# Laying the scan's 128 partitions out as 32 channels by 4 states

**Profiler page.** The page is one execution under the profiler, slowest core; times in us unless marked ns, Lnnn a source line. Parts: engine busy times, 40 slices in busy tenths (PEclk is TensorE's granted clock), DMA queues, the critical chain, the costliest instruction groups (busy, mean ns, idle before and its releaser), DMA issues. The chain is left out here.

```text
span 1188.7 us, 14281 instructions
## 1 busy us (share of the span) xinstructions
PE 760.6 (64%) x4819; PEld 369.5 (31%) x4856; DVE 849.2 (71%) x937; ACT 585.2 (49%) x949; POOL 310.2 (26%) x152
## 2 busy tenths in 40 slices
PE   3499588983256679996066678989055577305556
PEld 1277455552012136554011225646011112101111
DVE  2266356783699965876399986778389997638997
ACT  4488447783244427686144436787134342413332
POOL 2010000000366610000156630000145460015654
PEclk9699999997687899999577899999578788657788
DMA  6510700002321600002321520001321000132100
GB/s 245 139 42 15 154 7 2 1 37 95 127 110 46 155 20 2 1 2 88 141 92 77 122 61 5 1 1 57 132 94 73 0 1 18 62 132 93 67 0 18
DMA packets 28028, 75.30 MB, mean 63 GB/s; under 512 B 1968, under 2 KB 8112, under 8 KB 27696
## 3 DMA queue, kind: packets, MB, share of 16 engines
q1 hardware_dynamic: 27952, 74.34, 18.8%
HBM read 57.56 MB, written 16.78 MB: 63 GB/s over the span
## 5 line engine op out<-in xcount | busy, mean ns | idle before, releaser
L660 ACT ACTIVATE bank<-shared,minus_a 128x512 f32<-128x512 f32 x256 | 175.8, 691 | 363.7 <-DVE conv L1253 151.5
L487 POOL TENSOR_TENSOR probs<-conv,c_rep 128x1024 f32<-128x1024 f32 x84 | 198.8, 2368 | 271.6 <-DVE conv L1253 232.8
L1227 DVE TENSOR_TENSOR t_buf<-shared,bank 128x1024 f32<-128x1024 f32 x128 | 153.4, 1198 | 104.4 <-DMA shared<-scan_dram 104.4
L1062 DVE TENSOR_REDUCE neg_max<-bank 128x1 f32<-128x1024 f32 x128 | 156.0, 1221 | 84.0 <-PE bank L773 83.3
L931 PE MATMUL bank<-probs,par 128*32 128x512 f32 x512 | 192.4, 704 | 24.6 <-POOL probs L487 24.5
L585 ACT ACTIVATE probs<-bank,neg_max 128x1024 f32<-128x1024 f32 x128 | 144.4, 1128 | 66.8 <-DVE neg_max L1062 64.9
L574 ACT ACTIVATE shared<-bank 128x512 f32<-128x512 f32 x256 | 139.3, 602 | 63.6 <-PE bank L791 63.3
L907 PE MATMUL bank<-bc_parts,select 96*128 96x512 bf16 x64 | 28.9, 548 | 214.4 <-DVE t_buf L1227 214.4
L791 PE MATMUL bank<-par,probs 128*128 128x128 f32 x1024 | 135.4, 276 | 10.7 <-ACT shared L574 10.6
L791 PEld LDWEIGHTS bank<-par,probs 128*128 128x128 f32 x1024 | 119.4, 142 | 41.0 <-ACT shared L574 9.5
L498 POOL TENSOR_TENSOR u<-dt,xc 128x1024 f32<-128x1024 f32 x4 | 10.8, 2695 | 442.1 <-DVE dt L1211 442.1
(11 more groups left out here) (152 smaller groups left out, 879.5 us busy)
## 6 DMA issues: line engine op xcount, KB each, us to landing
shared<-scan_dram SPq DMA_DIRECT2D x64, 512.0 KB
shared<-parts_dram SPq DMA_DIRECT2D x64, 256.0 KB, 7.3
parts_dram<-bc_work SPq DMA_DIRECT2D x16, 384.0 KB, 3.1
scan_dram<-dt SPq DMA_DIRECT2D x8, 512.0 KB, 4.1
scan_dram<-u SPq DMA_DIRECT2D x8, 512.0 KB, 9.1
shared<-raw_dram SPq DMA_DIRECT2D x1, 3392.0 KB, 13.8
x_in<-x_dram SPq DMA_DIRECT2D x4, 512.0 KB, 17.4
out_dram<-u SPq DMA_DIRECT2D x4, 512.0 KB, 2.6
```

The source lines that it names most:

```text
L487: pool.tensor_tensor(weighted[:, n % 3, :], states[n % 3], c_rep[:, q, :], ALU.mult).then_inc(weighted_ready.sem, 1)
L660: act.activation(decay[(2 * n + m) % 3], replica[:, hf, 0, t, m * HALF:(m + 1) * HALF], ACT.Exp, scale=minus_a[:, tile * QUADS + q:tile * ...
L1062: dve.tensor_reduce(neg_max[:, s:s + 1], flat(scores[s % 2]), AX.X, ALU.max, negate=True).then_inc(max_ready.sem, 1)
L1227: dve.tensor_tensor(db_u[:, n % 3, :], replica[:, hf, 1, t, :], flat(b_rep), ALU.mult).then_inc(input_ready.sem, 1)
```

**Starting point.**

| what | value |
|---|---|
| median of the runs | 1193.29 us |
| span of the profiled execution (no other time of its own is listed) | 1188.7 us |
| DVE busy | 849.2 us (71%) |
| PE busy | 760.6 us (64%) |
| ACT busy | 585.2 us (49%) |
| POOL busy | 310.2 us (26%) |
| DMA queue of the program, share of 16 engines | 18.8% |
| copies from `scan_dram` into `shared` | 64 of 512.0 KB each |
| input product, DVE L1227 | 128 of 1198 ns |
| scans, DVE L1253 | 256, means of 1204 to 1277 ns |

**Reference program.**

```python
dt = softplus(dbl[..., :DT_RANK] @ W_dt + b_dt)       # (B, L, 256)
Bm, Cm = dbl[..., DT_RANK:DT_RANK + 16], dbl[..., DT_RANK + 16:]
A = -exp(A_log)                                       # (256, 16)

def step(h, inp):                                     # h is (B, 256, 16)
    dt_t, b_t, c_t, x_t = inp
    dA = exp(dt_t[:, :, None] * A)
    h = dA * h + dt_t[:, :, None] * b_t[:, None, :] * x_t[:, :, None]
    y = einsum('bdn,bn->bd', h, c_t)
    return (h, y)
```

**Patch.** The tile's copies get 32 outer rows (channels) of 4 equal rows each, in place of 4 outer rows of 32 channels. Partition p holds channel p // 4 and state p % 4, where it held channel p % 32 and state p // 32. The three parameter tables that follow from this are built on the host in the new order. Sizes, counts and order of all instructions stay.

```diff
                     for t in range(hf * 4, hf * 4 + 4):
                         for n in range(2):
                             sp.dma_start(replica[:, hf, n, t % 4, :],
-                                         scan_dram[n, t:t + 1].to_broadcast([4, 32, L])).then_inc(replicated[t].sem, 16)
+                                         scan_dram[n, t].unsqueeze(1).to_broadcast([32, 4, L])).then_inc(replicated[t].sem, 16)
...
-    cols["sum_states"] = (part[:, None] % 32 == np.arange(32)[None, :]).astype(np.float32)
+    cols["sum_states"] = (part[:, None] // 4 == np.arange(32)[None, :]).astype(np.float32)
...
-    cols["a_log"] = a["L3_conv_A_log"].reshape(TILES, 32, QUADS, 4).transpose(3, 1, 0, 2)
+    cols["a_log"] = a["L3_conv_A_log"].reshape(TILES, 32, QUADS, 4).transpose(1, 3, 0, 2)
...
-            hit = (which[:, None] == k) & (state[:, None] == q * 4 + np.arange(128)[None, :] // 32)
+            hit = (which[:, None] == k) & (state[:, None] == q * 4 + np.arange(128)[None, :] % 4)
```

**Estimate beforehand.** Copies from DRAM were taken to bound the head of each image's scan. Saving 19 us between tiles and 4 us on the first tile gives 23 an image, 92 in four: 1101 us, range 1090 to 1124.

**Effect.** New time over old: 0.9148, so faster.

The kernel takes 1092.02 us (median of four runs, 1086.52 to 1097.58) against 1193.03 us beside it: a ratio of 0.9148, with a 95% interval of 0.9109 to 0.9187. That is 101 us less. The profiled execution has a span of 1093.4 us, against 1188.7 us before. Every engine executes the same instructions in the same order, and DVE is busy for 847.9 us where it was busy for 849.2 us.

What follows compares the result with a forecast made beforehand.

Steps and rivals of the forecast that it cites:

- The copies bound the head of each scan: At each image's scan head, copies from DRAM bound the kernel; DVE waits 104.4 us for them over four images.
- The second half's copies land in time: DVE's 16 waits are all for the first half's four tiles; it does not wait for the second half's copies.
- At the 380 GB/s that share and rate extrapolate to, a tile takes about 2.8 us, allow 3 to 4: With 32 outer rows using all DMA engines, a tile's two 512 KB copies take 3 to 4 us instead of 9.9.
- the fifth slice: Profile slice with the attention's loads of 32 outer rows, DMA share 0.7; cited as a sign that 32 rows use all engines.
- From the first tile's product to the fourth's, 29.8 us become about 11: 19 saved: At each scan's head, DVE's 3.8 us a tile sets the pace: three gaps of 3.6 to 3.8 us, 19 us saved.
- The first tile, 8.8 us after its issue, comes 4 us sooner: In each image the scan's first tile, then 8.8 us behind its copy's issue, should arrive 4 us sooner.
- DVE bounds the rest of the scan, so it shifts as a whole, and little is given back to the preparation: After the head, DVE bounds the scan, which shifts whole; the preparation, paced by the scan's units, gets little of the gain back.

**Why the time fell by 101 us, and where the prediction of 1101 us was right and where it was low.**

**The main cause.** The DMA that copies a tile of dt or u into the 128 partitions ran on four of the 16 DMA engines, and now runs on all. In a stretch with nothing but these copies the share of the 16 engines was 0.25 at 103 GB/s; now it is 0.99 at 365 GB/s in the stretch with these copies and the stores issued behind them. DVE waited 104.4 us for the copies and now waits 2.7 us; the time fell by 101 us. With the new layout kept and only the number of outer rows put back to four, the kernel took 1194.98 us, as long as before (1196.03 us beside it). With the old layout kept and each copy cut into four plain ones of 32 rows, it took 1100.37 us. With 8 outer rows it took 1139.37 and 1152.82 us, and with 16 it took 1100.24 us. So the count of outer rows is the main cause, and the layout is how a single DMA comes to have 32 of them.

The 1092.02 us measured lie in the forecast range of 1090 to 1124 us, 2 us above its lower end. The forecast saving of 92 us was too small in two of its terms, the stretch and the first tile below.

The Trainium skill has this in "DMA: Bandwidth & Descriptors", section "Rules for kernel authors": an outermost dimension of a size c below 16, a leading zero-stride broadcast for one, "confines the whole DMA to at most c engines". The traces agree for 4 (0.25 to 0.26 of 16 engines) and for 16 and 32 rows (0.99 to 1.03), and for 8 (0.51 to 0.52 while the copies run alone). The time with 8 does not follow from the number of engines alone.

**"The copies bound the head of each scan."** Right. From DVE's last instruction before the scan to the fourth tile's product took 35.5, 35.3, 34.4 and 40.9 us in the four images; now it takes 9.9, 9.9, 11.0 and 13.3 us. These differences sum to 102 us. The spans of the two profiled executions differ by 95.3 us; the item on the preparation below says where the rest went.

**"The second half's copies land in time."** Right. With those alone in the old form the kernel took 1090.99 us.

**"At the 380 GB/s that share and rate extrapolate to, a tile takes about 2.8 us, allow 3 to 4."** Right. At 365 GB/s a tile of 1.05 MB takes 2.9 us, and the two products that waited in the last image started 3.03 us apart. From the second product on DVE needs 3.4 us to the next, so the copies no longer set the pace. But the rows left this rate open: 132 GB/s at a share of 0.3 and 245 at 0.6 allow 380 GB/s, while the fifth slice, from which the prediction took the share alone, has 154 GB/s at 0.7, at most 220 GB/s for all sixteen. A lower rate was possible: with 16 outer rows the copies ran at 246 GB/s.

**"From the first tile's product to the fourth's, 29.8 us become about 11: 19 saved."** The saving was low by 1 us or so an image. I added up durations, 1.22 + 2 x 1.28 = 3.8 us, or 3.6 with an allowance, for each of three gaps. But instructions on DVE overlap at their ends, as their starts show: 974.75 and 978.16 us for two products, 3.41 apart, for instructions that last 1.20 + 1.28 + 1.20 = 3.68 us. And between the first two products there is only one scan: in the first image, where no copy was waited for, they start 2.76 us apart. The stretch became 9.6, 9.6, 10.7 and 9.9 us, and 21.1, 21.0, 19.1 and 19.9 us were saved: 81 us, where the forecast had 76.

**"The first tile, 8.8 us after its issue, comes 4 us sooner."** This step was misread. The row that I took for the first issue (1034.88 us) was the second four of eight: the window began in the middle of them. The first issue of that group is at 1029.80 us, and the first product came 13.9 us behind it, now 6.2 us (962.06 to 968.27). The first tile therefore came 7.7 us sooner in the last image. In the other three DVE arrives some 9 us after the issue, so there only its wait of 4.3 to 4.4 us could be won, and all of it was. That the forecast of 4 us came out in these three is luck: it was worked out from the misread row, and DVE's arrival set it. The first tiles' gain was 21 us in all, where the forecast had 16. The two terms together, 81 and 21 us, are the 102 us won at the heads of the scans, against the 92 us forecast.

**"DVE bounds the rest of the scan, so it shifts as a whole, and little is given back to the preparation."** Right for the scan. From the fourth tile's product to the store of the output took 119.8, 119.8, 122.7 and 112.2 us in the four images before, and 119.7, 119.8, 123.3 and 112.2 us after. Outside the scans 6.3 us were lost between the two profiled executions. The stretches up to the store of u for the first half (the first from the start of the span, the others from the output of the image before) took 262.4, 109.8, 107.1 and 37.2 us before, and 264.0, 111.3, 108.7 and 38.9 us after. The first of them ends before any changed copy is issued, and the mean granted clock was 0.91 in its first 260 us, against 0.93; in the other profiled executions of this document it ends at up to 267.2 us. So the loss there is spread between executions. Whether the loss in the other three is spread too, or was given back because of the change, stays open. The scan after the head is bound by DVE, as this window of the last image shows (58.5 of 60 us busy, no DMA at all):

```profile
1000.00:1060.00 60.00, 33.61 (x80) 7.07 (x78) 58.52 (x52) 22.43 (x33) 35.46 (x16) 0.77 0.00 0
```

**What stays open.** Why the engines' rate differs between forms that all move 4 KB packets. Forms whose source is 8 or 16 rows, each repeated 16 or 8 times, moved 15 to 17 GB/s an engine; the plain copies of 32 rows moved 14 (234 GB/s over 16 engines). The form of 32 rows repeated 4 times moved 23 on average: in the last image 288 / (0.88 x 16) = 20 from 962 to 972 us, and 392 / (0.96 x 16) = 26 from 972 to 978 us, where the stores of the second half run as well. That of 4 rows repeated 32 times moved 25, and the old form of 32 rows repeated as a block 26. Reading every fourth row instead of adjacent ones helped 8 rows (1139 against 1153 us, ratios of 0.9501 and 0.9677 to the kernel before), but the distance was not varied alone for 16 or 32 rows. At 16 engines the difference in rate is worth 8 us here; at 8 engines the kernel took 25 us more than the old rate per engine would have given.

**What to carry to other kernels.**

When many transfers of ample size run at a low share of the DMA engines, look at the outermost dimension of their access patterns: with a leading broadcast of 4 the whole transfer had 103 GB/s, with the broadcast moved inside 32 rows 365 GB/s. Where the layout cannot move, cutting the transfer into plain copies that each have many outer rows gave nearly the same (1100 against 1092 us). Price the gain by what the waiting engine does between two arrivals, counted from start to start: once a tile comes faster than that, more bandwidth is worth nothing, and copies that are covered are worth nothing: the second half's ran at 101 GB/s again and the time stayed.

**What the runs showed of the hardware that was not expected.**

- More engines did not bring rate in proportion: 4 outer rows gave 103 GB/s, 8 gave 128 to 138, 16 gave 246, and 32 gave 365 (stores behind them included), all with the same bytes in 4 KB packets. With 16 and 32 rows the share is the same (1.03 and 0.99); the rate is not.
- SyncE's issuing stalls with the engines: eight issues of 512 KB took 24.9 us on four engines and 5.5 us on sixteen. The stores of the second half that followed on the same queue were held up too: in the last image the issue of the second one took 6.55 us, and takes 0.56 us now.
